# Moments of the second normalisation: from VectorE's moment operations to ScalarE's accumulating activations

## The edit

VectorE's two moment operations per head (`bn_stats` and `bn_aggr`) are gone, and so is ScalarE's `var2`, which took the pair's mean and variance from them. In their place ScalarE runs `stats2` once per head at the end of step t for head t-1: a sum of the 256 columns (Copy with accumulation), the negated mean, a sum of squared differences (Square with the mean as bias, with accumulation), and the variance plus epsilon. GpSimd's `rstd2_of` and ScalarE's `make_rows` wait for the two heads' counts.

```diff
@@ -101,8 +101,8 @@
         rstd1 = sb("rstd1", [P, 4])
         nmr1 = sb("nmr1", [P, 2, 1])
         xn = sb("xn", [P, 4, L])
-        st2 = sb("st2", [P, 2, 6])
-        mv2 = sb("mv2", [P, 4, 2])
+        sum2 = sb("sum2", [P, 2])
+        ssq2 = sb("ssq2", [P, 2])
         ve2 = sb("ve2", [P, 2])
         nm2 = sb("nm2", [P, 2])
         rstd2 = sb("rstd2", [P, 2])
@@ -444,7 +444,7 @@
                 pool.tensor_tensor(u[:, h % 2, :], xhat[:, h % 2, :], cr[:, h % RING, :], ALU.mult).then_inc(s_u, 1)
 
             def rstd2_of(p):
-                pool.wait_ge(s_ve2, p + 1)
+                pool.wait_ge(s_ve2, 2 * p + 2)
                 after(pool, s_nmr2, 2 * p)
                 after(pool, s_rowA, 2 * p)
                 pool.tensor_tensor(rstd2[:, :], ve2[:, :], neg_half[:, :], ALU.pow).then_inc(s_rstd2, 1)
@@ -545,17 +545,24 @@
                 act.activation(skip_mat[:, h % 2, :], same_b[:, :, :].rearrange("p b j -> p (b j)"), ACT.Copy,
                                scale=bias_pp[:, h:h + 1]).then_inc(s_smat, 1)
 
-            def var2(p):
-
-                a = 2 * p % 4
-                act.wait_ge(s_mv2, 2 * p + 2)
-                after(act, s_rstd2, p)
-                act.activation(ve2[:, :], mv2[:, a:a + 2, 1], ACT.Copy, bias=LN_EPS).then_inc(s_ve2, 1)
-                act.activation(nm2[:, :], mv2[:, a:a + 2, 0], ACT.Copy, scale=-1.0).then_inc(s_nm2, 1)
+            def stats2(h):
+
+                a = h % 2
+                act.wait_ge(s_xn, h + 1)
+                after(act, s_nmr2, h - 1)
+                after(act, s_rstd2, h // 2)
+                act.activation(junk[:, :], xn[:, h % 4, :], ACT.Copy, accum_out=sum2[:, a:a + 1]).then_inc(s_sum2, 1)
+                act.wait_ge(s_sum2, h + 1)
+                act.activation(nm2[:, a:a + 1], sum2[:, a:a + 1], ACT.Copy, scale=-1.0 / L).then_inc(s_nm2, 1)
+                act.wait_ge(s_nm2, h + 1)
+                act.activation(junk[:, :], xn[:, h % 4, :], ACT.Square, bias=nm2[:, a:a + 1],
+                               accum_out=ssq2[:, a:a + 1]).then_inc(s_ssq2, 1)
+                act.wait_ge(s_ssq2, h + 1)
+                act.activation(ve2[:, a:a + 1], ssq2[:, a:a + 1], ACT.Copy, bias=LN_EPS, scale=1.0 / L).then_inc(s_ve2, 1)
 
             def make_rows(p):
 
-                act.wait_ge(s_nm2, p + 1)
+                act.wait_ge(s_nm2, 2 * p + 2)
                 act.wait_ge(s_rstd2, p + 1)
                 for a in range(2):
                     act.activation(nmr2[:, a, :], nm2[:, a:a + 1], ACT.Copy, scale=rstd2[:, a:a + 1]).then_inc(s_nmr2, 1)
@@ -629,8 +636,8 @@
                     skip_matrix(t + 2)
                 if t % 2 == 0 and is_pair((t - 4) // 2):
                     soften((t - 4) // 2)
-                if t % 2 == 0 and is_pair((t - 2) // 2):
-                    var2((t - 2) // 2)
+                if t >= 1:
+                    stats2(t - 1)
 
             def take_xT(s, q):
                 act.wait_ge(s_xTps, s + 1)
@@ -662,7 +669,7 @@
             take_xT(0, 0)
             soften(PAIRS - 2)
             gate(0, 0)
-            var2(PAIRS - 1)
+            stats2(H - 1)
             weigh(PAIRS - 2)
             make_rows(PAIRS - 1)
             take_xT(1, 1)
@@ -752,11 +759,6 @@
                     dve.wait_ge(s_xst[h % 4], h // 4 * 16)
                 dve.tensor_tensor(xn[:, h % 4, :], mix_ps[:, MIX], base[:, h % 2, :], ALU.add).then_inc(s_xn, 1)
 
-            def moments(h):
-                dve.wait_ge(s_xn, h + 1)
-                after(dve, s_ve2, h // 2 - 1)
-                dve.bn_stats(st2[:, h % 2, :], xn[:, h % 4, :]).then_inc(s_st2, 1)
-
             def make_base(h):
 
                 landed(dve, s_x, h)
@@ -765,10 +767,6 @@
                 dve.tensor_tensor(mix_ps[:, SKIP], mix_ps[:, SKIP], cr[:, h % RING, :], ALU.mult).then_inc(s_skip, 1)
                 dve.wait_ge(s_skip, h + 1)
                 dve.tensor_tensor(base[:, h % 2, :], mix_ps[:, SKIP], xr[:, h % RING, :], ALU.add).then_inc(s_base, 1)
-
-            def moments_end(h):
-                wait_apart(dve, (s_st2, h + 1))
-                dve.bn_aggr(mv2[:, h % 4, :], st2[:, h % 2, :]).then_inc(s_mv2, 1)
 
             def choose(p):
 
@@ -870,11 +868,8 @@
                 sum_i(t, 0)
                 if t >= 1:
                     add_base(t - 1)
-                    moments(t - 1)
                 if t + 1 < H:
                     make_base(t + 1)
-                if t >= 1:
-                    moments_end(t - 1)
                 if t % 2 == 0 and is_pair((t - 4) // 2):
                     choose((t - 4) // 2)
                 if t % 2 == 1 and is_pair((t - 5) // 2):
@@ -917,8 +912,6 @@
 
             choose(PAIRS - 2)
             add_base(H - 1)
-            moments(H - 1)
-            moments_end(H - 1)
             gate(0, 0)
             place(PAIRS - 2)
             meta(0, 0)
```

More of the change, by code:

```diff
@@ L216, in xattn_ffn_kernel @@
         s_mixps, s_skip, s_base = sem("s_mixps"), sem("s_skip"), sem("s_base")
-        s_xn, s_st2, s_mv2 = sem("s_xn"), sem("s_st2"), sem("s_mv2")
+        s_xn, s_sum2, s_ssq2 = sem("s_xn"), sem("s_sum2"), sem("s_ssq2")
         s_ve2, s_nm2, s_rstd2, s_nmr2 = sem("s_ve2"), sem("s_nm2"), sem("s_rstd2"), sem("s_nmr2")
```

## The program it belongs to

```python
def _layernorm(x, axis=-1, eps=1e-05):
    m = jnp.mean(x, axis=axis, keepdims=True)
    v = jnp.var(x, axis=axis, keepdims=True)
    return (x - m) / jnp.sqrt(v + eps)
...
        kv = vr[:, :, :, None, :] * x2r[:, :, None, :, :]
        y = jnp.fft.irfft(jnp.fft.rfft(kv, n=fft_size) * k_f[None, :, None, None, :], n=fft_size)[..., :L]
        y = y + kv * skip
        out = jnp.einsum('bhijl,bhil->bhjl', y, x1r)
...
        for e in range(E):
            h = jax.nn.silu(x @ w1[e]) * (x @ w3[e])
            out = out + h @ w2[e] * weights[:, e:e + 1]
...
    x = x + _L0_xattn_ref(_layernorm(x, axis=-1), L0_xattn_k, fside_S2_0, ctx_2048, ctx_2048, 8)
    x = x + _L0_ffn_ref(_layernorm(x, axis=-1), L0_ffn_w_gate, L0_ffn_w1, L0_ffn_w3, L0_ffn_w2)
```

## Where the time went without the edit

| what | before |
|---|---|
| median of 3 runs | 399.56 us (399.52 to 400.29) |
| the profiled execution, its own time | 401.12 us |
| its span | 399.3 us |
| TensorE busy (matmul) | 338.8 us, 85% |
| VectorE busy | 211.3 us, 53% |
| ScalarE busy | 151.6 us, 38% |
| GpSimd busy | 179.7 us, 45% |
| 40 to 60 us: TensorE, VectorE, ScalarE, GpSimd busy | 20.00, 19.59, 12.36, 16.16 of 20 us |
| 60 to 80 us: the same | 19.96, 19.23, 12.95, 14.39 of 20 us |
| 100 to 120 us: the same | 19.82, 19.37, 13.36, 17.55 of 20 us |
| chain that ended last: TensorE, VectorE, ScalarE, GpSimd | 54%, 6%, 2%, 2% of the span |

### One profiled run, no edit

How to read it: one execution, slowest core, us unless ns; L and a number is a source line. 1 busy time by engine, 2 the same in 40 slices (tenths; PEclk the granted TensorE clock), 3 DMA queues, 4 the chain that set the end, 5 groups by cost and what they waited for, 6 DMA issues and landing times.

```text
span 399.3 us, 6365 instructions
## 1 busy us (share of the span) xinstructions
PE 338.8 (85%) x1463; PEld 237.5 (59%) x1464; DVE 211.3 (53%) x507; ACT 151.6 (38%) x410; POOL 179.7 (45%) x159
## 2 busy tenths in 40 slices
PE   1119999989998892966879999999999999999990
PEld 0014455545544441544457888888888888888870
DVE  1006999997998977224368773333333333333330
ACT  3433578564854330326536532222222222222210
POOL 3435786789898952134321222223333333333231
PEclk9999999998999988589989999999999999999997
DMA  3799856664754112123511333323323322323100
GB/s 89 225 269 332 255 160 213 198 203 156 234 160 160 61 46 67 41 79 80 134 26 41 54 53 54 54 49 53 54 49 52 44 46 38 50 42 53 29 2 0
DMA packets 37432, 39.98 MB, mean 100 GB/s; under 512 B 4897, under 2 KB 32289, under 8 KB 37409
## 3 DMA queue, kind: packets, MB, share of 16 engines
q1 hardware_dynamic: 29680, 30.75, 25.7%
q0 software_dynamic: 7152, 8.43, 12.9%
q10 hardware_dynamic: 576, 0.53, 0.5%
HBM read 26.14 MB, written 16.56 MB: 107 GB/s over the span
## 4 chain that ended last, share of the span: by engine, by line
PE 54%; DVE 6%; issue 4%; ACT 2%; POOL 2%; DMA 1%; POOLq 1%; SPq 0%; DVEq 0%; ACTq 0%
PE conv_ps L1099 24%; PE rank_ps L1141 7%; PE gate_ps L1141 7%; PE mix_ps L1131 4%; PE conv_ps L1079 3%; PE conv_ps L1141 2%; PE conv_ps L994 2%; PE vc_ps L1067 2%; DVE z L737 2%; PE gate_ps L1020 1%; POOL kv L434 1%; DVE mixT L743 1%; DVE gT L916 1%; DMA out_dram<-ys,idx 1%; DVE W13l L294 1%
## 5 line engine op out<-in xcount | busy, mean ns | idle before, releaser
L495 POOL DMA_INDIRECT out_dram<-ys,idx x39 | 60.7, 1556 | 146.9 <-ACT ys L658 140.7
L994 PE MATMUL conv_ps<-kv,toep 128*128 128x512 f32 x192 | 92.0, 625 | 0.0
L916 DVE COPY gT<-mix_ps 128x512 f32<-128x512 f32 x35 | 24.2, 692 | 92.4 <-PE mix_ps L1131 92.4
L1099 PE MATMUL conv_ps<-W13h,xTh 128*128 (+1 forms) x140 | 64.4, 460 | 0.0
L434 POOL TENSOR_TENSOR kv<-vcT 128x1024 f32<-128x1024 f32 x32 | 61.7, 1951 | 5.4 <-PE conv_ps L994 5.1
L994 PEld LDWEIGHTS conv_ps<-kv,toep 128*128 128x128 f32 x192 | 36.6, 199 | 37.6 <-issue 37.4
L1099 PE MATMUL conv_ps<-W13l,xTh 128*128 (+1 forms) x140 | 55.3, 395 | 0.0
L1099 PE MATMUL conv_ps<-W13h,xTl 128*128 (+1 forms) x140 | 55.2, 394 | 0.0
L737 DVE TENSOR_TENSOR z<-conv_ps,vcT 128x1024 f32<-128x1024 f32 x32 | 39.0, 1218 | 9.0 <-PE conv_ps L994 8.8
L457 POOL DMA_INDIRECT regions<-rows,dest x32 | 31.7, 990 | 25.8 <-DVE dest L810 18.5
L743 DVE TENSOR_REDUCE mixT<-z 128x128 f32<-128x1024 f32 x32 | 39.0, 1220 | 1.1
(11 more groups left out here) (150 smaller groups left out, 454.3 us busy)
## 6 DMA issues: line engine op xcount, KB each, us to landing
W<-in_L_ffn_w_dram SPq DMA_DIRECT2D x24, 512.0 KB, 5.3
xin<-regions SPq DMA_DIRECT2D x39, 129.0 KB, 2.6
xr<-in_x_dram SPq DMA_DIRECT2D x16, 128.0 KB, 2.7
cr<-in_ctx_dram SPq DMA_DIRECT2D x16, 128.0 KB, 2.8
toep<-kpad SPq DMA_DIRECT2D x16, 128.0 KB, 2.1
out_dram<-xn SPq DMA_DIRECT2D x16, 128.0 KB, 2.3
kpad<-in_L_xattn_k_dram SPq DMA_DIRECT2D x1, 1792.0 KB
regions<-filler SPq DMA_DIRECT2D x11, 129.0 KB, 3.4
```

What stands on the lines that cost most here:

```text
L495: pool.indirect_dma_start(out=out_rows, out_offset=bass.IndirectOffsetOnAxis(ap=idx[q4][:, :], axis=0), in_=ys[q][:, :], in_offset=None, b ...
L916: dve.tensor_copy(gT[:, q].rearrange("p m t -> p (m t)"), g).then_inc(s_gT, 1)
L994: mm = pe.matmul(conv_ps[m][:, c * 512:(c + 1) * 512], toep[:, h % 3, (m - n) * P:(m - n + 1) * P], kv[:, h % 2, n].rearrange("p b j i -> ...
L1099: mm = pe.matmul(bank, x_part[:, r, m, :], w_part, start=(m == 0 and w_part is high and x_part is xTh), stop=(m == LB - 1 and x_part is xTl))
```

## Expected

The prediction took four nearly balanced engines in the mixing stage, where waits count more than busy shares, with the path through ScalarE around 120 us: 399.6 + 1.0 + 0.6 + 0.6 = 401.8 us, range 398.8 to 404.8.

## Timing with the edit

New time over old: 1.0142, so slower.

| what | before | after |
|---|---|---|
| median, runs of the two taken on the same chip | 399.54 us (399.10 to 400.29, 4 runs) | 405.29 us (404.19 to 405.92, 4 runs) |
| after over before, 95% interval | | 1.0142 (1.0112 to 1.0171) |
| the profiled execution, its span | 401.12, 399.3 us | 405.82, 404.0 us |
| VectorE busy | 211.3 us | 203.3 us |
| ScalarE busy | 151.6 us | 172.9 us |

The change made the kernel 5.75 us slower. VectorE lost 8.0 us of work, ScalarE gained 21.3 us, and neither number is near the difference. The profiled execution of the kernel before took 1.6 us more than its median and that of the kernel after 0.5 us more, so the two traces differ by 4.7 us only. Medians and ratios leave out the one execution on record that counts as slow (402.70 us, in the last experiment).

A forecast was written before the change was run, and what follows sets the result against it.

The forecast's parts named there:

- The path that was named: Mixing stage, pair of heads around 120 us: ScalarE's statistics, GpSimd's rstd, ScalarE's nmr and xhat, TensorE's transposes idle 1.87 us.
- +1.6 for the last such delay, less 0.6, so +1.0: Transposes at 122.1 us: xhat 1.6 us late reaches the stage's end, less 0.6 for next step's moments on VectorE.
- most delays do not add up: Mixing stage: GpSimd's untouched work paces later pairs, and faster VectorE gives back up to 1.2 us per pair.
- +0.6 for the earlier pairs, where TensorE has no idle time: Earlier pairs of the mixing stage: no TensorE idle time to absorb the delay, about 0.6 us added.
- +0.6 in the tail: After the last head's xn: 1.6 us of ScalarE work moves rstd from 168.88 to near 169.5 us; rows and expert product follow.
- the way to 396.5 us: Rival: VectorE, over 95% busy from 40 to 80 us, paces mixing; a third of 9.6 us realised; chance of faster 0.2.

The follow-up runs named there:

- the last experiment: Changed kernel with ten extra TensorE products ahead of each of two waits for xhat (heads 10, 14) and the last pair's moments on VectorE: 398.68 us, ratio 0.9978.

## Afterwards

### Why the prediction was wrong

**The direction and the path were right, the size was not.** 401.8 us were forecast, in a range from 398.8 to 404.8 us; 405.29 us were measured. The path that was named, statistics, nmr, xhat and the waiting transposes on TensorE, is the one that lost time in the mixing stage. The main cause of the measured loss is a term that the sum did not have: TensorE's clock falls to half behind the longer idle time.

**The main cause.** With xhat 1.3 us later behind its inputs, TensorE idled 2.71 us from 86.6 us and 2.40 us from 121.4 us, where the kernel before idled 1.60 and 1.87 us in the same places. In the profile after, the granted clock then stood at half: 0.51 of full speed from 124 to 131 us, where it had been 1.00. The same products, from the transposes of xhat to those of the next head, took 10.53 us instead of 7.19 us, and VectorE waited 3.77 us for the convolution instead of 0.90 us. With ten useless products put into each of the two idle times, and xhat just as late, the clock stayed at 1.00 and the kernel took 400.88 us: 4.4 of the 5.7 us came back. The same kind of products in the kernel before changed nothing (399.39 us, ratio 0.9996). With the odd steps' new instructions moved behind xhat, the kernel took 401.58 us.

The Trainium skill, page "TensorE: Matmul & The Clock Gate", section "Part 1: The HAM clock gate (the "warmup" mystery)", says that "the default state is throttled, and activity releases the throttle". The trace agrees as far as it goes: 0.51 behind the idle time, 1.00 where it was filled with products.

**"+1.6 for the last such delay, less 0.6, so +1.0."** This step failed: only the delay of the last late xhat was to reach the end, at its own length, and the clock was put at nothing. In the two traces that delay brought 1.35 us (the kernel after was 0.31 us behind at 122 us and 1.66 us when the transposes started), near the forecast of 1.0, and the half clock behind it 3.35 us more (5.01 us behind at the next z). An earlier late xhat, near 89 us, did the same with 1.32 and 1.66 us. With useless products in the idle times and the last pair's moments on VectorE, xhat was as late as ever and the kernel took 398.68 us (ratio 0.9978, 0.9945 to 1.0011), so the late xhat by itself, in a kernel with VectorE relieved, costs nothing that stands out of this interval. That most delays do not add up was partly right: of the 5.01 us, 3.82 were made up by the last z of the stage, 1.68 of them while the kernel before had a stretch at half clock of its own (139 to 143 us).

**"+0.6 for the earlier pairs, where TensorE has no idle time."** It did not show. Near 80 us the transposes started at 79.28 us instead of 80.47 us, 1.19 us earlier, of which 0.61 us were there already at the first convolution (28.60 instead of 29.21 us). The loss began at 89 us, with the first long idle time.

**"+0.6 in the tail."** The mechanism was right, and the term was too small. From the last xn to rstd it took 0.83 us longer (2.37 instead of 1.54 us), and the expert product behind them came 0.92 us later. In the traces more was lost behind it: the next tile's first expert product was another 0.84 us later, with a longer stretch at half clock in between, and another 0.7 us were lost by the end. With the last pair's moments put back on VectorE the kernel took 402.85 us, 2.4 us less than the change (1.4 us by the ratios); with the odd steps' moments behind xhat the same edit gave 2.5 us (401.58 to 399.09 us), and with the useless products 2.2 us (400.88 to 398.68 us). So the tail is worth about 2 us by the medians, three times the forecast. That price is not firm: from the last xn to the end the traces show 234.5 us in the change and 231.7 us with the last pair back, but 233.1 us with the odd steps' moments behind xhat and 233.2 us with the last pair back on top of that.

**VectorE as the pace of the mixing stage (the way to 396.5 us).** It fell. From 40 to 60 us VectorE's busy time went down from 19.59 to 18.30 of 20 us, and xn still came every 6.45 us (42.31, 48.76, 55.21 us before; 41.26, 47.70, 54.15 us after), with TensorE busy for all of the 20 us in both. With ScalarE's work for 14 heads off the path and the last pair on VectorE, VectorE was relieved of 0.6 us per head and the kernel took 399.09 us (ratio 0.9993, 0.9961 to 1.0025). Over 95% busy did not make VectorE the limit.

**ScalarE's load.** 21.3 us more of busy time cost nothing measurable by themselves: in that same run ScalarE still did the moments of 14 heads. Moving them behind xhat alone gave back 3.7 us.

### What to carry to other kernels

Where TensorE waits for another engine, price the wait by what it does to the granted clock, not by its length alone: here two waits made longer by a late xhat cost 4.4 us, and that came back when TensorE was kept busy through them, with xhat no earlier. Work moved to an engine with a low busy share should go behind that engine's last operation on the path, into one of its waits; the same instructions put a few operations later cost 3.7 us less. A busy share of TensorE says nothing of this, since it counts slow work as busy (7.00 of 7 us at clock 1.00 and at 0.51): read the granted clock of the stretch beside it.

### What the runs showed of the hardware

Behind the longest of these idle times TensorE ran at half clock each time: behind 2.71 and 2.40 us in the change, and behind 2.70 and 2.41 us with only the last pair back on VectorE. At shorter ones the length alone did not decide. Behind 1.87 us (before, 122 us), 1.92 us (the odd steps' moments behind xhat, 121 us) and 1.88 us (useless products in the change, 106 us) the clock stayed full; behind 1.87 us (the odd steps' moments behind xhat and the last pair on VectorE, 104 us), 1.88 us (useless products in the kernel before, 105 us) and 1.60 us (before, 89 us) it fell. What decides between them was not settled here.

Taking a stretch at half clock away did not always save time. In the kernel before, useless products removed the one from 92 us, and z was 2.46 us ahead; but a new stretch stood at 107 to 110 us, behind the next idle time of 1.88 us, and by 112 us the lead was gone (median 399.39 us, ratio 0.9996). In the change, where the two stretches were longer, the same remedy gave 4.4 us, and no such new stretch stood there.
